# Both neighbour aggregates in three split passes, with the order of the low parts, masks and one attention row rearranged

**Trace summary.** How to read it: one execution, slowest core, us unless ns; L and a number is a source line. 1 busy time by engine, 2 the same in 40 slices (tenths; PEclk the granted TensorE clock), 3 DMA queues, 4 the chain that set the end, 5 groups by cost and what they waited for, 6 DMA issues and landing times.

```text
span 73.8 us, 1437 instructions; the slowest of 8 cores (72.9 to 73.8 us)
## 1 busy us (share of the span) xinstructions
PE 66.9 (91%) x422; PEld 55.4 (75%) x422; DVE 54.9 (74%) x158; ACT 46.2 (63%) x90; POOL 23.8 (32%) x60
## 2 busy tenths in 40 slices
PE   3999999999999999999999999989999999999100
PEld 1343988869994487889999999579999898799000
DVE  5200899709999999959987799963299869999800
ACT  0634596399493690678667199696569299952700
POOL 5162871019998538000004200010000701218800
PEclk9999999999999999999999999999999999999985
DMA  0979999989999800000000000000000000000073
GB/s 0 254 129 229 292 311 327 276 198 371 346 295 246 310 23 0 0 4 0 0 0 9 0 4 0 0 0 0 0 0 9 0 0 4 0 0 0 0 206 78
DMA packets 4633, 7.24 MB, mean 98 GB/s; under 512 B 401, under 2 KB 1810, under 8 KB 4626
## 3 DMA queue, kind: packets, MB, share of 16 engines
q1 hardware_dynamic: 3952, 6.88, 31.7%
q10 hardware_dynamic: 674, 0.27, 1.5%
HBM read 6.63 MB, written 0.52 MB: 97 GB/s over the span
## 4 chain that ended last, share of the span: by engine, by line
PE 77%; DVE 14%; POOL 2%; issue 2%; DVEq 0%
PE bank L1451 10%; PE bank L1216 6%; PE bank L1217 6%; PE bank L1218 6%; PE bank L1512 5%; PE bank L1463 5%; PE bank L1356 5%; PE bank L1438 4%; PE bank L1226 4%; PE bank L1222 4%; PE bank L1223 4%; PE bank L1482 3%; DVE AT_low L850 3%; PE bank L1493 3%; PE bank L1269 3%; DVE attention_space L1080 2%
## 5 line engine op out<-in xcount | busy, mean ns | idle before, releaser
L1216 PE MATMUL bank<-hh,wh 128*128 128x256 f32 x39 | 11.2, 287 | 0.0
L1217 PE MATMUL bank<-hl,wh 128*128 128x256 f32 x39 | 11.0, 282 | 0.0
L1218 PE MATMUL bank<-hh,wl 128*128 128x256 f32 x39 | 11.0, 282 | 0.0
L371 POOL TENSOR_TENSOR rstd<-mv,half_power 128x2 f32<-128x2 f32 (+1 forms) x3 | 2.8, 927 | 18.4 <-DVE mv L931 18.4
L1451 PE MATMUL bank<-z,attention_space 128*128 128x128 f32 x64 | 8.3, 278 | 0.1
L1451 PEld LDWEIGHTS bank<-z,attention_space 128*128 128x128 f32 x64 | 7.6, 192 | 0.5 <-DVE attention_space L1037 0.3
L1217 PEld LDWEIGHTS bank<-hl,wh 128*128 128x128 f32 x39 | 7.4, 189 | 0.2
L1216 PEld LDWEIGHTS bank<-hh,wh 128*128 128x128 f32 x39 | 7.4, 190 | 0.0
L1218 PEld LDWEIGHTS bank<-hh,wl 128*128 128x128 f32 x39 | 7.4, 189 | 0.0
L995 DVE TENSOR_TENSOR AT<-E,adjT 128x512 f32<-128x512 f32 x8 | 7.1, 891 | 0.1
L522 ACT ACTIVATE E<-bank 128x512 f32<-128x512 f32 x8 | 4.6, 587 | 2.4 <-PE bank L1269 1.4
(11 more groups left out here) (167 smaller groups left out, 184.0 us busy)
## 6 DMA issues: line engine op xcount, KB each, us to landing
adjT<-adjT_dram SPq DMA_DIRECT2D x2, 1024.0 KB, 13.6
adj_in<-adj_dram SPq DMA_DIRECT2D x2, 1024.0 KB, 15.5
attention_space<-weights_dram SPq DMA_DIRECT2D x1, 576.0 KB, 7.5
xT<-xT_dram SPq DMA_DIRECT2D x2, 256.0 KB, 5.6
attention_space<-weights_dram SPq DMA_DIRECT2D x2, 256.0 KB, 6.1
gate_w<-weights_dram SPq DMA_DIRECT2D x1, 384.0 KB, 10.8
out_dram<-out_sb ACTq DMA_DIRECT2D x1, 256.0 KB, 2.7
out_dram<-out_sb SPq DMA_DIRECT2D x2, 128.0 KB, 3.2
```

The costliest lines, as they stand in the source:

```text
L1216: pe.matmul(out, w[0], r[0], start=start, stop=False)
L1217: pe.matmul(out, w[0], r[1], start=False, stop=False)
L1218: return pe.matmul(out, w[1], r[0], start=False, stop=stop)
```

**Starting point.**

| | before |
|---|---|
| median of 3 runs | 76.08 us (75.6 to 82.31) |
| profiled execution | 75.63 us, span 73.8 us on the slowest core |
| TensorE (PE) busy | 66.9 us, 91% of the span |
| VectorE (DVE) busy | 54.9 us, 74% |
| ScalarE (ACT) busy | 46.2 us, 63% |
| GpSimd (POOL) busy | 23.8 us, 32% |
| the chain that ended last | PE 77%, DVE 14%, POOL 2%, issue 2% |
| mean granted TensorE clock, slowest core | 0.984 |

**Task.**

```python
# x: (16, 512, 128), adj: (16, 512, 512)
h = relu(bn1(conv1d(x.T, conv1_w)));  h = bn2(conv1d(h, conv2_w, pad=8))      # 17 taps
x_conv = relu(h + x.T).T
s = x @ w_se.T + b_se                                # 3 numbers a node
A = exp(-squared_distance(s)) * adj
x_nmp = einsum('bnm,bmd->bnd', A, relu(x @ w_msg.T + b_msg))     # the aggregate
gi = concat([x_conv, x_nmp]) @ w_ih.T + b_ih;  gh = x @ w_hh.T + b_hh
x = layernorm(x + gru(gi, gh, x))
z = x @ W.T + bW                                     # then attention on the graph
att = softmax(concat([where(adj > 0, leaky(ai + aj.T), -9e15), sink]))[:, :, :n]
out = layernorm(x + att @ z)
```

**Patch.**

- Graph 0's aggregate is done in three passes as well, and stands behind the hidden gates of graph 0 rather than ahead of them. ScalarE and VectorE write the high and low parts of its mask-weighted distances and messages (five VectorE and four ScalarE instructions more).
- The low parts of the summed taps and of the hidden weights move from GpSimd to VectorE; five edge masks move from VectorE to GpSimd.
- The exponentials get a buffer for each chunk in place of two in turn, and the turned distance terms of graph 1 another PSUM bank.
- The bias row is loaded already spread over the partitions (128 rows of 262 floats) by a DMA that ScalarE issues behind the first activation; the matmul and the copy that spread it are gone.
- In graph 1 the low part of chunk 0 is written ahead of graph 0's scores, chunks 1 and 2 ahead of the score masks, and chunk 3 straight behind them, ahead of the convolution's sum.
- The fourth attention row of graph 0 is done in two halves around the first turn of graph 1's probabilities.
- The store of graph 0 is split between two queues.

```diff
@@ gpsimd
-            weights_low("sums")
             fold_gate_biases()
             h_difference(1)
-            weights_low("hh")
             distance_squares(1)
+            edge_mask(0, 0)
+            edge_mask(0, 1)
+            place_sinks()
             edge_mask(1, 1)
-            place_sinks()
+            edge_mask(1, 0)
+            edge_mask(1, 2)
+            edge_mask(1, 3)
@@ scalar
-            def masked_high(c):
+            def masked_high(g, c):
-                act.wait_ge(s[f"AT_done{c}"], G)
+                act.wait_ge(s[f"AT_done{c}"], g + 1)
+                if g:
+                    act.wait_ge(s["nmp_mm"], g)
                 act.activation(AT_high[:, c, :], AT[:, c, :], ACT.Copy).then_inc(s[f"AT_high_done{c}"], 1)
...
-                act.dma_start(row[:], rows_dram).then_inc(row_loaded, 16)
+            def load_rows():
+                act.dma_start(rows[:], rows_dram).then_inc(rows_loaded, 16)
...
             h_out(0)
-            rows_out()
+            load_rows()
...
             weights_high("far")
+            weights_high("sums")
             message_relu(0)
             V_out(0)
             U_out(0)
-            weights_high("sums")
             x_high(1)
+            weights_high("hh")
             exp_dist(0, 0)
             exp_dist(0, 1)
             h_out(1)
+            masked_high(0, 0)
             exp_dist(0, 2)
             exp_dist(0, 3)
-            weights_high("hh")
+            masked_high(0, 1)
             h_odd_high(1)
+            masked_high(0, 2)
+            masked_high(0, 3)
...
             exp_dist(1, 0)
+            exp_dist(1, 1)
             n_gate(0)
-            exp_dist(1, 1)
...
+            exp_scores(0, 3)
             conv_relu(1)
-            exp_scores(0, 3)
             aggregate_out(1)
@@ vector
             sum_taps(0)
+            sum_taps(1)
             messages(0, 0)
             messages(0, 1)
-            sum_taps(1)
             distance_terms(0)
             fold_att_const()
-            x_low(0)
             sum_taps(2)
             sum_taps(3)
             h_difference_low(0)
             weights_low("far")
             weights_low("near")
+            message_low(0)
+            weights_low("sums")
+            shared_sum(0)
             messages(1, 0)
-            shared_sum(0)
+            weights_low("hh")
             mask_AT(0, 0)
             mask_AT(0, 1)
+            x_low(0)
             centre_W()
             mask_AT(0, 2)
+            mask_AT(0, 3)
             messages(1, 1)
-            mask_AT(0, 3)
+            conv_sum_up(0)
+            masked_low(0, 0)
+            masked_low(0, 1)
+            masked_low(0, 2)
+            masked_low(0, 3)
+            gate_weights_low()
             distance_terms(1)
-            conv_sum_up(0)
-            edge_mask(0, 3)
-            edge_mask(0, 2)
-            gate_weights_low()
+            conv_low(0)
             h_odd_low(1)
-            conv_low(0)
-            edge_mask(0, 0)
-            edge_mask(0, 1)
             aggregate_low(0)
             h_difference_low(1)
             x_low(1)
-            edge_mask(1, 0)
-            edge_mask(1, 2)
-            edge_mask(1, 3)
-            message_low()
+            edge_mask(0, 2)
+            edge_mask(0, 3)
+            message_low(1)
...
             mask_AT(1, 3)
+            masked_low(1, 0)
             z_columns(0)
             norm_shift(0)
             z_rows(0)
-            masked_low(0)
-            masked_low(1)
+            masked_low(1, 1)
+            masked_low(1, 2)
             mask_scores(0, 0)
             mask_scores(0, 1)
             mask_scores(0, 2)
             mask_scores(0, 3)
-            masked_low(2)
+            masked_low(1, 3)
             conv_sum_up(1)
-            masked_low(3)
@@ tensor
             def aggregate(g):
-                pe.wait_ge(s["msg_done"], g + 1)
-                pe.wait_ge(s["E_done"], C * g + 3)
+                pe.wait_ge(s["msg_low_done"], g + 1)
+                pe.wait_ge(s["E_done"], C * (g + 1))
                 for c in range(C):
-                    pe.wait_ge(s[f"AT_done{c}"], g + 1)
-                    last = pe.matmul(B_A[:], msg[:, c, :], AT[:, c, :], start=c == 0, stop=c == C - 1)
...
+                    pe.wait_ge(s[f"AT_high_done{c}"], g + 1)
                     pe.matmul(B_A[:], msg_high[:, c, :], AT_high[:, c, :], start=c == 0, stop=False)
                     pe.matmul(B_A[:], msg_low[:, c, :], AT_high[:, c, :], start=False, stop=False)
+                    pe.wait_ge(s[f"AT_low_done{c}"], g + 1)
                     last = pe.matmul(B_A[:], msg_high[:, c, :], AT_low[:, c, :], start=False, stop=c == C - 1)
...
             conv1(0)
-            rows_everywhere()
             attention_bias()
...
             conv1(1)
+            message(1, 0)
             distances(0, 0)
             distances(0, 1)
-            message(1, 0)
             conv2_even(0, PLAIN_EVEN, EVEN)
             distances(0, 2)
+            distances(0, 3)
             conv2_odd(0, 0, 2)
             message(1, 1)
-            distances(0, 3)
             conv2_odd(0, 2, ODD)
-            aggregate(0)
             turn_W()
             hidden_gate(0)
-            rz_hidden(0, (0, 1))
+            rz_hidden(0, (1, 0))
+            aggregate(0)
...
-            aggregate_three()
+            aggregate(1)
...
-            attention(0, 3)
+            attention(0, 3, 0, 2)
             p_turn(1, 0)
+            attention(0, 3, 2, 4)
             p_turn(1, 1)
```

More of the change, by code:

```diff
@@ L100, in resnorm_kernel @@
         gru_half = sb("gru_half", [P, 3])
-        row, ones = sb("row", [1, AUG + D + 2]), sb("ones", [1, P])
         rows = sb("rows", [P, AUG + D + 2])
@@ L120, in resnorm_kernel @@
         msg_raw = sb("msg_raw", [P, C, AUG])
-        msg = sb("msg", [P, C, D])
         msg_high, msg_low = sb("msg_high", [P, C, D], F32R), sb("msg_low", [P, C, D], F32R)
@@ L127, in resnorm_kernel @@
         U, V = sb("U", [P, N], F32R), sb("V", [P, N], F32R)
-        E, AT = sb("E", [P, 2, N]), sb("AT", [P, C, N])
+        E, AT = sb("E", [P, C, N]), sb("AT", [P, C, N])
         conv_sum = sb("conv_sum", [P, N])
@@ L163, in resnorm_kernel @@
         MSG_BANK = [(B_A, B_D)] * (G - 1) + [(B_D, B_C)]
+        UV_BANK = [B_A] * (G - 1) + [B_D]
         Y_BANK = [B_C] * (G - 1) + [B_R, B_Z]
@@ L206, in resnorm_kernel @@
         first_loaded, W_loaded = sem("first_loaded"), sem("W_loaded")
-        cols_loaded, row_loaded = sem("cols_loaded"), sem("row_loaded")
-        ones_set, rows_mm, rows_ready = sem("ones_set"), sem("rows_mm"), sem("rows_ready")
+        cols_loaded, rows_loaded = sem("cols_loaded"), sem("rows_loaded")
         x_loaded = [sem(f"x_loaded{g}") for g in range(G)]
@@ L277, in _ @@
             sp.dma_start(adj_in[:, 1], rows_of(adj_dram, 1)).then_inc(adj_loaded[1], 16)
[L279 to L283, removed]
+            for g, first_chunk, end in ((0, 0, C // 2), (G - 1, 0, C // 2), (G - 1, C // 2, C)):
+                sp.wait_ge(s[f"out_done{g}"], end)
+                sp.dma_start(out_dram[g].rearrange("(c p) d -> p c d", p=P)[:, first_chunk:end, :],
+                             out_sb[:, g, first_chunk:end, :]).then_inc(out_stored, 16)
+            sp.wait_ge(out_stored, 16 * 4)
         @block.gpsimd
@@ L388, in mask_AT @@
                     pool.wait_ge(s["nmp_mm"], g)
-                pool.tensor_tensor(AT[:, c, :], E[:, c % 2, :], adjT[:, g, c, :], ALU.mult).then_inc(s[f"AT_done{c}"], 1)
+                pool.tensor_tensor(AT[:, c, :], E[:, c, :], adjT[:, g, c, :], ALU.mult).then_inc(s[f"AT_done{c}"], 1)
             def x_low(g):
@@ L514, in V_out @@
                     act.wait_ge(UV_zeroed, 2)
-                act.activation(V[0:KU, :], B_A[VOFF:VOFF + KU, :], ACT.Copy).then_inc(s["V_done"], 1)
+                act.activation(V[0:KU, :], UV_BANK[g][VOFF:VOFF + KU, :], ACT.Copy).then_inc(s["V_done"], 1)
             def exp_dist(g, c):
@@ L519, in exp_dist @@
                 act.wait_ge(s["dist_mm"], i + 1)
-                if i >= 2:
-                    act.wait_ge(s[f"AT_done{(i - 2) % C}"], (i - 2) // C + 1)
-                act.activation(E[:, c % 2, :], (B_A, B_B)[c % 2][:], ACT.Exp).then_inc(s["E_done"], 1)
+                if g:
+                    act.wait_ge(s[f"AT_done{c}"], g)
+                act.activation(E[:, c, :], (B_A, B_B)[c % 2][:], ACT.Exp).then_inc(s["E_done"], 1)
             def conv_relu(g):
@@ L593, in U_out @@
                     act.wait_ge(UV_zeroed, 2)
-                act.activation(U[0:KU, :], B_A[0:KU, :], ACT.Copy).then_inc(s["U_done"], 1)
+                act.activation(U[0:KU, :], UV_BANK[g][0:KU, :], ACT.Copy).then_inc(s["U_done"], 1)
             def x_high(g):
@@ L621, in message_relu, with store @@
                     act.wait_ge(s["nmp_mm"], g)
-                act.activation(msg_high[:] if g else msg[:], msg_raw[:, :, 0:D], ACT.Relu).then_inc(s["msg_done"], 1)
-            def masked_high(c):
```

(69 more changed lines are left out.)

**After the run.** New time over old: 1.0817, so slower.

The change made the kernel slower: the ratio of after to before is 1.0817, with a 95% interval of 1.0759 to 1.0874. The medians are 82.18 us after (81.68 to 86.03, 6 runs) and 75.9 us before (75.53 to 82.31, 6 runs). The few runs far above their median are left out of the ratio.

A forecast was written before the change was run, and what follows sets the result against it. TensorE was taken to bound the kernel, with 77% of the chain. Terms: 0.65 + 0.7 + 0.15 - 0.3 - 0.2 = 1.0 us saved from 75.63 us profiled or median 76.08; forecast 74.8 us, between 73.7 and 75.9.

The forecast's parts named there:

- That TensorE bounds the kernel and a wait of it costs its length: Whole kernel: TensorE holds 77% of the chain; a removed matmul saves its time unless the new order makes TensorE wait.
- That the rows would land at 10.5 to 11 us: Spread bias load, issued near 7.2 us: lands at 10.5 to 11, and the message sums, at 8.19 before, wait.
- That TensorE would lose what the bias matmul gave and 0.3 us more: Behind the late bias rows: steps move back over 2 us; TensorE loses the bias matmul's 0.71 us and about 0.3 more.
- The way to the other side: Bias rows 2 us or more later still: TensorE stands still, graph 0's aggregate delayed, about 77 us; slower by over 2%: 0.08.
- The two aggregates: Graph 0's aggregate falls from 3.43 to 2.8 us, 0.65 saved; graph 1's from 3.5 to 2.8, 0.7 saved.
- The split attention row: Graph 1's turn that starts at 62.17 us goes at most some tenths earlier: 0.1 to 0.2 us saved.
- VectorE being late by 0.2 us: Ahead of graph 0's aggregate: five more VectorE instructions, mostly covered by the hidden gates moved ahead; 0.2 us allowed.

**Why the prediction was wrong.**

The main cause of the 8% is one load. The bias rows, spread over 128 partitions, are loaded behind the first activation, at 6.71 us, when SyncE has issued ten loads already, and they land at 14.46, with the DMA engines at a share of 0.97 in between. VectorE's message sums wait for them, 14.56 us for 8.19, and in VectorE's fixed order the tap sums wait behind those, so TensorE, which bounds the kernel, stands still for 4.36 us and 1.11 us. With the bias row spread by TensorE again, and all else as changed, the kernel took 74.34 us, 2% below the 75.73 of the kernel before, so the load costs 7.6 us of the changed kernel's 81.98 and the rest of the change is worth 1.4; with the late load alone put into the kernel before it took 83.93 us, and with the same load issued at 1.16 us the changed kernel took 75.0.

- **That TensorE bounds the kernel and a wait of it costs its length** held, and a wait cost more than its length, by the clock below. Of the 8.0 us at the end of graph 0's taps 7.7 were left at VectorE's last outputs. The two aggregates behind that point were 1.5 us shorter, but TensorE then waited 0.61 us for the attention terms and 0.42 us for exponentials.
- **That the rows would land at 10.5 to 11 us** is the step that failed. It took the 3.3 us of a load of 8.5 KB at 0.7 us, ahead of the large loads, for one of 131 KB at 6.7 us. The load was issued half a microsecond earlier than forecast and took 7.75 us. The same load issued at 1.16 us took 4.4 us. Whether it stood behind the large loads or shared their bandwidth was not separated. The Trainium skill, "DMA: Bandwidth & Descriptors", section "Issuing engines are not separate DMA queues", says that transfers started by different engines run on the same 16 DMA engines and interleave. The trace is in line with that: issued by ScalarE, beside SyncE's loads, it still took 7.75 us.
- **That TensorE would lose what the bias matmul gave and 0.3 us more**, about 1 us in all, was the term mis-sized by this: it was 8.6 us, the 8.0 us and the 0.57 us of its lead. The message sums were late by 6.4 us rather than by somewhat over 2, and the slack that was to hide most of 2 us left 5.5 us of waits out of 6.4; the other 3.1 us are the clock's.
- **What an idle TensorE does to its clock** was not in the sum. After 4.36 us of idle time its clock was granted at 0.50 (1.2 GHz) from 18 to 24 us, and 3.1 us of longer matmuls followed on the slowest core. With filler matmuls in the waits the clock stayed at 1.00 and the kernel took 80.64 us for 81.98, so the clock accounts for 1.3 us of the time; the slowest cores of the two traces, with message sums at 14.56 and 14.54 us, differ by 2.5 us behind the taps. The Trainium skill, "TensorE: Matmul & The Clock Gate", section "What's actually happening", names the same two levels and has idleness as what lowers the clock; the trace agrees, with stretches at 1.00 in the wait, and 0.84 and then 0.50 on average behind it.
- **The way to the other side**, rows that land 2 us or more later still, was the right mechanism in its start. It had TensorE stand still ahead of the turn of the terms, which cost 1.11 us; the longer stop, 4.36 us, came ahead of the third tap sum's products. VectorE's backlog, which was to delay graph 0's aggregate, made no wait there, and the 77 us left out the clock.
- **The two aggregates** came out as forecast, in the trace after: graph 0's in 2.72 us (32.49 to 35.21) for 3.43, with 0.65 us forecast to be saved, and graph 1's in 2.72 us (53.75 to 56.47 in the chain) for 3.49 (45.27 to 48.76, from its first matmul's start to the start of the next group), with 0.7 forecast.
- **The split attention row**, forecast at 0.1 to 0.2 us, gave nothing that the traces show; no run has it alone. With the bias row spread by TensorE, TensorE waits 0.43 us for ScalarE's exponentials ahead of graph 1's first turn, and from that turn to VectorE's last row moments it takes 6.72 us (61.33 to 68.05), as before (62.15 to 68.87): the work that was moved filled time in which TensorE would have waited for ScalarE in any case.
- **VectorE being late by 0.2 us** was near in size and not in place: with the bias row spread by TensorE, TensorE waits 0.23 us for the attention terms, and not at graph 0's aggregate. That the gains and the allowance, 0.65 + 0.7 + 0.15 - 0.2 = 1.3 us, come close to the 1.4 us (75.73 to 74.34) measured without the late load is partly luck. On the slowest cores the aggregates gave 1.5 us, the waits of 0.23 and 0.43 us took 0.7 of it, and the end behind VectorE's last outputs, which stood in no sum, was 0.4 us shorter (the split store, below).

**What to carry to other kernels.**

Price a load by one of its size, issued at its time: 3.3 us for 8.5 KB issued in the first microsecond said little of 131 KB issued at 6.71 us after ten other loads, which took 7.75. What an engine with a fixed order of work waits for holds back all that stands behind it there, needed or not: here tap sums that needed no bias. A constant that every later step needs is issued first or made on chip; here issuing it at the start took the kernel from 81.98 to 75.0 us, and TensorE's spread of a single row was better still by about half a microsecond. The Trainium skill, "DMA: Bandwidth & Descriptors", section "Rules for kernel authors", has it as issue early and wait late: the load at 1.16 us, landed by 5.6 and hidden, agrees.

**What the runs showed that was not expected.**

- The split of graph 0's store over two queues seems to shorten the end, though it stood in no sum: from the start of VectorE's last outputs to the end of the span it is 4.3 to 5.1 us over the eight cores in the two kernels that do not split it, and 3.8 to 4.5 us in the four that do. No run changed the split alone.
- The loss differs from core to core in one execution, by the landing of the rows and by the clock. After the change the message sums start at 13.59 to 14.95 us, the mean granted clocks are 0.978 to 0.944, the spans 76.9 to 80.5 us; with the fillers the clocks are 0.991 to 1.000 and the spans 77.0 to 78.0 us.
